# A language-model tower on one core: three instruction streams merged anew for each engine

## The chip, the cores and the metric

The kernel runs on one core of one Trainium2 chip. The metric is the device time of one execution in microseconds (us). The engines are PE (TensorE, the matrix engine, with its weight loads shown as PEld), DVE (VectorE), ACT (ScalarE), POOL (GpSimd) and SP (the queue that issues DMAs). Each engine runs its own instructions strictly in the order in which they are written, and waits on semaphores for the others.

## The reference

128 sequences of 128 tokens pass through an embedding, an attention block and a transformer block with a mixture of experts. All arithmetic is in fp32.

```
h = W.T[x], zero where x == 0                                   # 128 x 128 x 192
h = h + attn0(layernorm(h))                                     # 12 heads of 16
y = layernorm(h); z = ln(y, g1, b1)
x = y + attn1(z)                                                # 12 heads of 16
x = x + gelu(x @ mlp_w1 + b) @ mlp_w2 + b                       # 192 -> 768 -> 192
xm = ln(x, g2, b2); comb = softmax of the top 2 of 4 gate logits
out = h + x + sum over e of comb[e] * (gelu(xm @ w1[e] + b1[e]) @ w2[e] + b2[e])
```

All four experts are computed for every token and weighted with comb, which is zero for two of them.

## The kernel before

The 128 sequences are cut into 32 groups of four (T = 4, 512 tokens). The weights stay in SBUF. For each group there is an attention part, a list of steps `ATT` for both layers (L = 0, 1), and a feed-forward part, a list `FFN` for five blocks (block 0 is the dense one, 1 to 4 the experts). The attention of group g + 1 is run beside the feed-forward of group g. So `drive` (L362) writes for each engine first the whole attention of group 0, then 31 times both parts merged by a string of A and F, and last the feed-forward of group 31 alone. The strings (`PE_ORDER`, `ACT_ORDER`, `DVE_ORDER`, `POOL_ORDER`, each its own) are written out by hand and fix the order of every engine's instructions. There are no loops on the chip; everything is unrolled. An engine that has nothing to do in a step skips it.

The steps that matter here, a digit pair behind a name being layer or block and index:

- `up b m` (PE L868 to L878, 5 matmuls of 512 columns into one of two PSUM banks U; ACT gelu L564 into `hid`). U has two banks, so `up` n waits for the gelu of n - 2.
- `down b t` (PE L1036, 6 fp32 matmuls, shown as 12, into the single bank DB; DVE adds DB into `xf`, L766 or L773). The next `down` waits for that add.
- `peak L t` (PE L944, 24 small score matmuls into A, DVE maximum L708). The same step then turns the maxima of t - 1 with three transposes into OB (L955), and DVE adds them to q (L715).
- `prob L t` (PE L969, scores again, transposed; ACT exp L539). The same step then does P times V of t - 1 into OB (L981), and DVE copies OB to `raw` (L722). `ctx` transposes `raw` (L987) and DVE scales it (L729, L732). A is one buffer, so each of these waits for the reader of the step before. OB is one bank too.
- `out L i` (PE L885 to L895, output projection; DVE adds it to the residual, L742).
- `stats 1`: DVE takes mean and variance (L635, L641), POOL makes two inverse roots, a_rs[0] for the layer norm and a_rs[1] for the two norms in a row (L449, L450, then one power over both, L453). `norm 1` (DVE, four instructions of L648, nx<-r) writes the normalised tokens, `turn 1` transposes them on PE (L900, L906), and `keep 1` (DVE, L648, r<-r) writes the once normalised residual.
- `sum e` (POOL, e = 0 to 3): L488 for e = 0, else L494 and L496, collects the experts' biases weighted with comb. It may run any time between `share` (DVE, comb ready, L828) and `total` (POOL L501, the last add before the store).

Around `norm 1` the order of each engine before is as follows. PE: out 0 0, out 0 1, down 2 0, up 3 1, down 2 1, turn 1. DVE: out 0 1, stats 1, down 2 0, norm 1, turn 1, keep 1. POOL: norm (L479), sum 0, stats 1, sum 1, sum 2, sum 3, v 1.

Of the kernel before, what the change touches and what calls it, by code (L numbers as in the profile page):

```python
# [11 lines left out]
P = 128  # L12
# [35 lines left out]

def ffn_steps():
    steps = [("up", 0, m) for m in range(MH)] + [("down", 0, t) for t in range(T)]  # L50
    steps += [("stats", 0, 0), ("norm", 0, 0), ("turn", 0, 0), ("up", 1, 0), ("gate", 0, 0), ("up", 1, 1), ("rank", 0, 0),
              ("up", 1, 2), ("share", 0, 0)] + [("up", 1, m) for m in range(3, MH)]
    for b in range(1, NB):
        for m in range(MH):
            steps += [("up", b + 1, m)] if b + 1 < NB else []
            steps += [("down", b, m)] if m < T else []
            steps += [("sum", 0, m)] if b == 1 and m < NEXP else []
            steps += [("total", 0, m - 1)] if b == NB - 1 and 0 < m <= T else []
    return steps
# [3 lines left out]
FFN = ffn_steps()  # L63


PE_ORDER = "FAFFFFFFAFAFAFAFAAAFFAFFFFAFFFAFAFFAFFAAFFAFFAAFAFAFAFFAFAFAFAAFFAFAAAFAAAFAAFAFAFFFAFAFFAAFFAFAAFAAFAFAFAFAFFFAAFFFA"
ACT_ORDER = "FAFAFFFFFFFFAFAFAAFAFFAAFFFAFAFAFFFFAAAAFAAFFAFFFAFFAAFAFFAFFFAAAAAFAAFAAFAFAFFFFFAAAFAFAFAAAFFAFAAFAAAFFAAFFAFAFFFFF"
DVE_ORDER = "FAFFFAFFFFAFAFFFAFAAFFAAFFAFAFAAAFFFFFAAAFFFAFAFFFFAAFFAAFAFFAAAFAAAFFAAFAAAFFAFAAFFFFAFFAAFAAFAFAFAFFAAFAFFAFAFAFAFF"
POOL_ORDER = "AFFFFFAAAAFFFAFAAAFAFFFAAAFAFFAAFAFAAFAFAAFAFAFFAFAAFFAFAFAFAFFAFFFFFAFFAFAFFAAFFFFAAAAAFAFFFAAFFFFFAAFFAAAFAFFAFAFFF"
assert all(o.count("A") == len(ATT) and o.count("F") == len(FFN) for o in (PE_ORDER, ACT_ORDER, DVE_ORDER, POOL_ORDER))  # L70


def tower(nc, x_ids, W, qk_w, v_w, qk_b, v_b, out_w, out_b, ln1_g, ln1_b, mlp_w1, mlp_b1, mlp_w2, mlp_b2,
# [6 lines left out]
    with ctx:  # L80
# [26 lines left out]
        A = ctx.enter_context(nc.psum_tensor("att", [P, J, 512], F32))  # L107

# [100 lines left out]
        ve_ready = sem("ve_ready", 2)  # L209
        rstd_ready = sem("rstd_ready", 2)  # L210
# [151 lines left out]
        def drive(eng, attention, feed_forward, order):  # L362

            for step in ATT:
                attention(0, *step)

            def both(g_att, g_ffn):
                a, f = iter(ATT), iter(FFN)
                for c in order:
                    if c == "A":  # L370
                        attention(g_att, *next(a))
                    else:
                        feed_forward(g_ffn, *next(f))

            for g in range(1, groups):
                both(g, g - 1)
            for step in FFN:
                feed_forward(groups - 1, *step)
# [3 lines left out]
        def _(pool):  # L382
# [43 lines left out]
            def attention(g, step, L, i):  # L426
# [9 lines left out]
                elif step == "stats":  # L436
# [9 lines left out]
                    else:  # L446
                        pool.wait_ge(nx_ready, count(nx_ready, g, 1))
                        apart(pool, g)
# [53 lines left out]

            drive(pool, attention, feed_forward, POOL_ORDER)


        @block.scalar
        def _(act):
            def attention(g, step, L, i):
# [26 lines left out]
                elif step == "prob" and i < T:  # L535
# [41 lines left out]
            drive(act, attention, feed_forward, ACT_ORDER)  # L577
# [3 lines left out]
        def _(dve):  # L581
# [73 lines left out]
            def attention(g, step, L, i):  # L655
# [3 lines left out]
                elif step == "stats" and L == 0:  # L659
                    dve.wait_ge(emb_in, count(emb_in, g, 16 * T))  # L660
                    dve.wait_ge(keep_ready, count(keep_ready, g, 1))
                    for t in range(T):
                        ins = dve.tensor_scalar(emb[:, t, :], emb[:, t, :], keep[:, t:t + 1], None, ALU.mult)
                    ins.then_inc(h0_ready, 1)
# [5 lines left out]
                elif step == "keep":  # L670
                    normalise(g, r0, r1, a_mv, a_rs[:, 0, :], rstd_ready, 2, x1_ready)
# [30 lines left out]
                elif step == "peak":  # L702
                    if i < T:
                        n = T * L + i
                        dve.wait_ge(s_done, count(s_done, g, n + 1))
                        if any_yet(topt_done, g, n - 1):
                            dve.wait_ge(topt_done, count(topt_done, g, n - 1))
                        dve.tensor_reduce(top[:, i % 2, :, :].rearrange("p c (j r) -> p j c r", j=J)[:, :, :, D],  # L708
                                          A[:, :, 0:CW].rearrange("p j (c n) -> p j c n", c=C),
                                          AX.X, ALU.max).then_inc(top_out, 1)  # L710
                    if i > 0:
                        n = T * L + i - 1
                        dve.wait_ge(topt_done, count(topt_done, g, n + 1))
                        mine = q[:, :, (i - 1) * P:i * P]
                        dve.tensor_tensor(out=mine, in0=OB[:, 0:CW].rearrange("p (c n) -> p c n", c=C), in1=mine,  # L715
                                          op=ALU.add).then_inc(q_less, 1)
                elif step == "prob" and i > 0:
                    n = T * L + i - 1
# [3 lines left out]
                    dve.tensor_copy(raw[:, (i - 1) % 2, :], OB[:, 0:CW]).then_inc(raw_out, 1)  # L722
# [108 lines left out]

            drive(dve, attention, feed_forward, DVE_ORDER)


        @block.tensor
        def _(pe):
# [72 lines left out]
            def attention(g, step, L, i):  # L909
# [23 lines left out]
                elif step == "peak":  # L933
                    if i < T:
                        if i == 0:
                            pe.wait_ge(k_out, count(k_out, g, C * (L + 1)))
                            pe.wait_ge(v_out, count(v_out, g, 2 * L + 2))
                        else:
                            pe.wait_ge(top_out, count(top_out, g, T * L + i))
                        tok = slice(i * P, (i + 1) * P)  # L940
                        for c in range(C):
                            for j in range(J):
                                rows = slice(SR * j, SR * (j + 1))
                                mm = pe.matmul(A[:, j, c * P:(c + 1) * P], q[rows, c, tok], k[rows, c, tok],  # L944
                                               start=True, stop=True)
                        mm.then_inc(s_done, 1)
                    if i > 0:
                        n = T * L + i - 1
                        pe.wait_ge(top_out, count(top_out, g, n + 1))
                        if i > 1:  # L950
                            pe.wait_ge(q_less, count(q_less, g, n))
                        elif any_yet(ctx_out, g, T * L):
                            pe.wait_ge(ctx_out, count(ctx_out, g, T * L))
                        for c in range(C):
                            mm = pe.transpose(OB[:, c * P:(c + 1) * P], top[:, (i - 1) % 2, c, :], ident[:, :])  # L955
                        mm.then_inc(topt_done, 1)
                elif step == "prob":
                    if i < T:
                        n = T * L + i
                        if i == 0:  # L960
                            pe.wait_ge(top_out, count(top_out, g, T * (L + 1)))
                        else:
                            pe.wait_ge(exp_done, count(exp_done, g, n))
                        pe.wait_ge(q_less, count(q_less, g, n + 1))
                        tok = slice(i * P, (i + 1) * P)
                        for c in range(C):
                            for j in range(J):
                                rows = slice(SR * j, SR * (j + 1))
                                mm = pe.matmul(A[:, j, c * P:(c + 1) * P], k[rows, c, tok], q[rows, c, tok],  # L969
                                               start=True, stop=True)  # L970
                        mm.then_inc(st_done, 1)
# [118 lines left out]
```

## Time and profile before

| what | value |
|---|---|
| time, median of 3 runs | 4595.4 us (4592.7 to 4606.23) |
| the profiled execution | 4600.5 us, its span 4598.8 us |
| PE busy | 92% of the span |
| PEld, DVE, ACT, POOL busy | 79%, 48%, 45%, 21% |
| mean granted PE clock | 0.965 |
| DVE maximum L708 | 1758 ns each, 256 of them |
| ACT exp L539, ACT gelu L564 | 1453 ns and 688 ns each |
| ACT table load (between gelu and exp) | 1283 ns each |

PE is busy nearly all the time. The span is made of an opening (weights, the attention of group 0), 31 nearly equal periods of 139.05 us (from 2002.43 to 2141.48 us for one of them, by the start of the first norm), and the last feed-forward. A granted clock of 1.0 is 2.4 GHz, 0.5 is 1.2 GHz.

### The profile page before, as it was taken

To read this page: it belongs to the slowest core of one execution; us is meant where nothing else is said; L and a number is where in the kernel's file an instruction comes from. 1 tells how busy PE (TensorE), PEld (TensorE's weight loads), DVE (VectorE), ACT (ScalarE), POOL (GpSimd) and SP (SyncE) were. 2 spreads that over 40 slices of the span, in tenths; PEclk is the share of its full clock that TensorE was granted. 3 is DMA by queue.
4 is the path that set the end of the run, shared out by engine and by line. 5 is a ranking of instruction groups with operands and counts; after the bars stand their busy time and mean duration, and the time that the engine had idled before them with its cause. 6 is when DMAs were issued, how large, how long until landed. Compare 5 with 4: busy or idle time off the path is not lost.

```text
span 4598.8 us, 90861 instructions
## 1 busy us (share of the span) xinstructions
PE 4249.5 (92%) x38260; PEld 3632.9 (79%) x38260; DVE 2230.3 (48%) x4846; ACT 2055.8 (45%) x2584; POOL 952.0 (21%) x855
## 2 busy tenths in 40 slices
PE   5899999999999999999999999999999999999998
PEld 4687778787778777778877787887787887788777
DVE  4444544545544545544445545445445455444451
ACT  1344454444445444444444444444454444444442
POOL 1121221221221221221211212212212212212211
PEclk8799999999999999999999999999999999999999
DMA  3000000000000000000000000000000000000000
GB/s 86 5 8 4 5 8 8 8 8 2 7 8 8 8 8 2 8 8 8 8 8 1 8 8 8 8 4 6 8 8 8 8 3 6 8 8 8 8 1 8
DMA packets 40374, 40.43 MB, mean 9 GB/s; under 512 B 12064, under 2 KB 36512, under 8 KB 39968
## 3 DMA queue, kind: packets, MB, share of 16 engines
q1 hardware_dynamic: 33824, 22.03, 1.7%
q0 software_dynamic: 6144, 12.59, 1.0%
q8 instruction: 303, 4.96, 0.5%
q14 instruction: 103, 0.84, 0.1%
HBM read 22.02 MB, written 12.58 MB: 8 GB/s over the span
## 4 chain that ended last, share of the span: by engine, by line
PE 80%; DVE 10%; issue 5%; POOL 4%; ACT 1%; SPq 0%; DMA 0%; DVEq 0%; POOLq 0%; ACTq 0%
PE db L1036 23%; PE u L868 6%; PE att L944 5%; PE att L969 5%; PE u L872 5%; DVE nx L648 5%; PE u L878 5%; PE u L869 5%; PE u L875 5%; PE ob L981 4%; PE ob L955 2%; PE att L900 2%; PE ob L987 2%; DVE top L708 2%; PE att L906 1%
## 5 line engine op out<-in xcount | busy, mean ns | idle before, releaser
L1036 PE MATMUL db<-w,hid 128*128 128x192 f32 x7680 | 1383.5, 330 | 39.3 <-DVE xf L766 32.0
L1036 PEld LDWEIGHTS db<-w,hid 128*128 128x128 f32 x7680 | 1247.4, 190 | 111.6 <-DVE xf L766 51.4
L564 ACT ACTIVATE hid<-u,b 128x512 f32<-128x512 f32 x960 | 648.6, 688 | 866.5 <-PE u L878 864.2
L708 DVE TENSOR_REDUCE top<-att 128x12 f32<-128x1536 f32 x256 | 450.1, 1758 | 268.7 <-PE att L944 268.7
L539 ACT ACTIVATE prob<-att 128x1536 f32<-128x1536 f32 x256 | 372.0, 1453 | 400.8 <-PE att L969 399.8
L868 PE MATMUL u<-fa,w_hi 128*128 128x512 f32 x960 | 449.8, 469 | 12.6 <-ACT fa L554 10.6
L501 POOL TENSOR_TENSOR xf<-xf,eb 128x192 f32<-128x192 f32 x128 | 75.6, 591 | 1614.7 <-DVE xf L773 1614.7
L872 PE MATMUL u<-fa,w_hi 128*128 128x512 f32 x960 | 390.1, 406 | 0.0
L878 PE MATMUL u<-fa,w_tail 128*128 128x512 f32 x960 | 387.9, 404 | 0.0
L869 PE MATMUL u<-fa,w_lo 128*128 128x512 f32 x960 | 387.1, 403 | 0.0
L875 PE MATMUL u<-fa,w_tail 128*128 128x512 f32 x960 | 385.3, 401 | 0.0
L722 DVE COPY raw<-ob 128x384 f32<-128x384 f32 x256 | 142.8, 558 | 488.2 <-PE ob L981 488.2
L773 DVE SCALAR_TENSOR_TENSOR xf<-db,comb,xf 128x192 f32<-128x192 f32 x512 | 211.0, 412 | 317.3 <-PE db L1036 316.8
L546 ACT ACTIVATE nx<-nx 128x256 f32<-128x256 f32 x128 | 53.4, 417 | 660.4 <-DVE nx L648 591.2
L900 PE MATMUL att<-ident,nx 128*128 128x128 f32 x512 | 94.7, 317 | 215.9 <-DVE nx L648 214.5
L944 PEld LDWEIGHTS att<-k,q 32*128 32x128 f32 x6144 | 199.3, 190 | 105.2 <-issue 67.2
L944 PE MATMUL att<-k,q 32*128 32x128 f32 x6144 | 248.5, 292 | 18.0 <-DVE top L708 15.4
L900 PEld LDWEIGHTS att<-ident,nx 128*128 128x128 f32 x512 | 71.5, 161 | 231.0 <-DVE nx L648 211.8
L969 PE MATMUL att<-q,k 32*128 32x128 f32 x6144 | 246.8, 290 | 3.1 <-ACT prob L539 3.1
L868 PEld LDWEIGHTS u<-fa,w_hi 128*128 128x128 f32 x960 | 186.4, 194 | 75.8 <-issue 47.9
L648 DVE TENSOR_SCALAR nx<-r,a_mv,a_rs 128x192 f32<-128x192 f32 x128 | 210.8, 1705 | 68.1 <-POOL a_rs L453 68.1
L564 ACT ACT_TABLE_LOAD x188 | 241.2, 1283 | 3.3
(188 smaller groups left out, 7205.6 us busy)
## 6 DMA issues: line engine op xcount, KB each, us to landing
out<-xf SPq DMA_DIRECT2D x128, 96.0 KB, 1.6
w<-in_exp_w SPq DMA_DIRECT2D x4, 576.0 KB, 9.7
emb<-in_table,idx POOLq DMA_INDIRECT x128
hid<-in_exp_w SPq DMA_DIRECT2D x4, 384.0 KB, 4.0
hid<-in_exp_w SPq DMA_DIRECT2D x8, 192.0 KB, 4.3
w<-in_mlp_w SPq DMA_DIRECT2D x1, 576.0 KB, 7.0
idx<-in_ids SPq DMA_DIRECT2D x32, 2.0 KB, 1.6
hid<-in_qk_w SPq DMA_DIRECT2D x2, 192.0 KB, 5.3
```

What stands on the lines that cost most here:

```text
L539: act.activation(prob[:, i % 2, :, :], A[:, :, 0:CW], ACT.Exp, scale=SCALE).then_inc(exp_done, 1)
L564: act.activation(hid[:, b % 2, i, :], U[u % 2][:, :], ACT.Gelu, bias=b1[:, b, i:i + 1]).then_inc(gelu_done, 1)
L648: ins = dve.tensor_scalar(dst[:, t, 0:E], src[:, t, 0:E], mv[:, t, 0:1], rs[:, t:t + 1], ALU.subtract, ALU.mult)
L708: dve.tensor_reduce(top[:, i % 2, :, :].rearrange("p c (j r) -> p j c r", j=J)[:, :, :, D], A[:, :, 0:CW].rearrange("p j (c n) -> p j c n" ...
L868: pe.matmul(dst, w.hi[:, cols], x[0][:, :], start=True, stop=False)
L869: pe.matmul(dst, w.lo[:, cols], x[0][:, :], start=False, stop=False)
L872: pe.matmul(dst, w.hi[:, cols], x[1][:, :], start=False, stop=False)
L875: pe.matmul(dst, w.tail[:, cols], x[2][:, :], start=False, stop=False)
L878: return pe.matmul(dst, w.tail[:, cols], x[3][:, :], start=False, stop=True)
L944: mm = pe.matmul(A[:, j, c * P:(c + 1) * P], q[rows, c, tok], k[rows, c, tok], start=True, stop=True)
L969: mm = pe.matmul(A[:, j, c * P:(c + 1) * P], k[rows, c, tok], q[rows, c, tok], start=True, stop=True)
L1036: mm = pe.matmul(dst, hid[:, b % 2, m, tok], w2[b][:, m, :], start=(m == 0), stop=(m == MH - 1))
```

## The change

It has five parts.

1. `FFN` is split into a stream of `up` steps (with stats, norm, turn, gate, rank, share) and one of `down` steps (with sum and total). Each engine's string now has A, U and D, and all four strings are new.
2. `peak` is split into `peak` and `less` (the transposes and the add to q), `prob` into `prob` and `pv` (P times V and the copy). Within the attention their order is as before, but the other streams' steps may now stand between them. Nothing in their work changes; `SIDE` is a view of OB.
3. `stats 1` on POOL computes a_rs[1] first and then a_rs[0], in two additions and two powers of 4 columns instead of two additions and one power of 8. `norm 1` waits for the first, `keep 1` for the second.
4. The embedding's mask is one multiplication of 128x768 by a broadcast `keep` instead of four of 128x192 by a column.
5. `drive` runs 32 times through the string, and a stream that is used up is skipped. So the last feed-forward is no longer in the order of `FFN` but in that of the string without its A.

Work per group is otherwise the same. Around `norm 1` the orders are now as follows. PE: out 0 0, out 0 1, up 3 2, up 3 3, up 3 4, up 3 5, down 2 0, turn 1. DVE: out 0 0, down 1 3, out 0 1, stats 1, norm 1, turn 1, keep 1. POOL: norm, sum 0, sum 1, sum 2, sum 3, stats 1, v 1.

PE's order at the end of layer 1 was: prob 1 4 (P times V of t = 3), down 4 0, ctx 1 3, down 4 1. It is now: down 4 0, pv 1 3, ctx 1 3, down 4 1.

```diff
-        steps += [("peak", L, t) for t in range(T + 1)]
         for t in range(T + 1):
-            steps += [("prob", L, t)] + ([("ctx", L, t - 1)] if t else [])
+            steps += ([("peak", L, t)] if t < T else []) + ([("less", L, t - 1)] if t else [])
+        for t in range(T + 1):
+            steps += ([("prob", L, t)] if t < T else []) + ([("pv", L, t - 1), ("ctx", L, t - 1)] if t else [])
...
+def up_steps():
+    steps = [("up", 0, m) for m in range(MH)] + [("stats", 0, 0), ("norm", 0, 0), ("turn", 0, 0)]
+    steps += [("up", 1, 0), ("gate", 0, 0), ("up", 1, 1), ("rank", 0, 0), ("up", 1, 2), ("share", 0, 0)]
+    steps += [("up", 1, m) for m in range(3, MH)]
+    return steps + [("up", b, m) for b in range(2, NB) for m in range(MH)]
+
+def down_steps():
+    steps = []
+    for b in range(NB):
+        for t in range(T):
+            steps += [("down", b, t)] + ([("sum", 0, t)] if b == 1 else []) + ([("total", 0, t)] if b == NB - 1 else [])
     return steps
...
+AHEAD = 0
+PE_ORDER = "UAUUUAUUUUDDDAADAAAAUAUUAUUUUAUUAAAUAADAADUDDAAUAAAUUAAADAUAUDADAUDUAAAUUUUDAAAUAAAAUADADADAAADAAUUAADUAADAAADAAAUADADADDADAADDAD"
...
+POOL_ORDER = "DADUAAUDAAAAUUADAAUAUADAAUUAUUAADDUADAAAAAADDDADAAUAADADUADAAUDDUUAUUDAAAUAADUUUAAUAUAAUDAAUUAAUAAUDADDAAAUAAADUUDUDDAAUUAAAUADAA"
...
+            a = iter([(g,) + step for g in range(groups) for step in ATT])
+            u = iter([(g,) + step for g in range(groups) for step in UPS])
+            d = iter([(g,) + step for g in range(groups) for step in DOWNS])
+            for _ in range(len(ATT) + AHEAD):
+                attention(*next(a))
+            for _ in range(groups):
                 for c in order:
+                    step = next({"A": a, "U": u, "D": d}[c], None)
+                    if step is not None:
+                        (attention if c == "A" else feed_forward)(*step)
...
-                        pool.tensor_scalar(a_ve[:, 0, :], a_mv[:, :, 1], EPS, None, ALU.add)
-                        pool.tensor_scalar(a_ve[:, 1, :], a_mv[:, :, 1], 1.0 + EPS, EPS * EPS, ALU.mult,
-                                           ALU.add).then_inc(ve_ready, 1)
-                        pool.wait_ge(ve_ready, count(ve_ready, g, 2))
-                        pool.tensor_tensor(out=a_rs[:, :, :], in0=a_ve[:, :, :], in1=mhalf[:, :, :],
-                                           op=ALU.pow).then_inc(rstd_ready, 1)
+                        for part, mul, add in ((1, 1.0 + EPS, EPS * EPS), (0, 1.0, EPS)):
+                            if part == 0:
+                                pool.wait_ge(nx_ready, count(nx_ready, g, 1))
+                            apart(pool, g)
+                            pool.tensor_scalar(a_ve[:, part, :], a_mv[:, :, 1], mul, add, ALU.mult, ALU.add).then_inc(ve_ready, 1)
+                            pool.wait_ge(ve_ready, count(ve_ready, g, 3 - part))
+                            pool.tensor_tensor(out=a_rs[:, part, :], in0=a_ve[:, part, :], in1=mhalf[:, part, :],
+                                               op=ALU.pow).then_inc(rstd_ready, 1)
...
-                    for t in range(T):
-                        ins = dve.tensor_scalar(emb[:, t, :], emb[:, t, :], keep[:, t:t + 1], None, ALU.mult)
-                    ins.then_inc(h0_ready, 1)
+                    dve.tensor_tensor(out=emb[:, :, :], in0=emb[:, :, :], in1=keep[:, :].unsqueeze(2).to_broadcast([P, T, E]),
+                                      op=ALU.mult).then_inc(h0_ready, 1)
```

## Rows read from the trace of the kernel before

**Rows 1.** The page, part 1: busy us (share of the span) and instructions of each engine.
```profile
PE 4249.5 (92%) x38260; PEld 3632.9 (79%) x38260; DVE 2230.3 (48%) x4846; ACT 2055.8 (45%) x2584; POOL 952.0 (21%) x855
```

**Rows 2.** Windows, one period: length, PE, PEld, DVE, ACT, POOL busy, clock, DMA, GB/s.
```profile
2000.00:2139.00 139.00, 130.58 (x1193) 111.68 (x1193) 68.73 (x149) 64.55 (x81) 29.60 (x27) 0.98 0.02 7
```

**Rows 3.** Waits of PE, 200 to 4460 us: line waited for, us in total, times, longest.
```profile
PE att L900 <- DVE nx L648: 196.6, 31, 6.4
PE db L1036 <- DVE xf L766: 29.8, 60, 3.3
...
PE att L944 <- DVE top L708: 7.5, 31, 0.2
PE db L1036 <- DVE xf L773: 5.5, 30, 0.2
```

**Rows 4.** Timeline of one period around norm 1: start us, us, engine, line, operation [idle before].
```profile
2058.27 0.56 DVE L742 TENSOR_TENSOR r<-att,r 128x384 f32<-128x384 f32 x1 [0.46 <-PE att L895]
...
2060.50 0.23 POOL L449 TENSOR_SCALAR a_ve<-a_mv 128x4 f32<-128x4 f32 x1 [32.49 <-DVE a_mv L641]
...
2061.07 1.67 POOL L453 TENSOR_TENSOR a_rs<-a_ve,mhalf 128x8 f32<-128x8 f32 x1
...
2062.70 1.47 POOL L494 TENSOR_TENSOR n<-eb,comb 128x768 f32<-128x768 f32 x1
2062.84 6.76 DVE L648 TENSOR_SCALAR nx<-r,a_mv,a_rs 128x192 f32<-128x192 f32 x4 [2.13 <-POOL a_rs L453]
...
2069.66 1.11 PE L900 MATMUL att<-ident,nx 128*128 128x128 f32 x4 [6.37 <-DVE nx L648]
```

**Rows 5.** The same four instructions in the opening, where no sum runs; and all of them.
```profile
127.15 1.25 DVE L648 TENSOR_SCALAR nx<-r,a_mv,a_rs 128x192 f32<-128x192 f32 x4 [2.43 <-POOL a_rs L453]
...
L648 DVE TENSOR_SCALAR nx<-r,a_mv,a_rs x128: 373/1630/1958, 127.2 to 4438.6; 128x192 f32<-128x192 f32 x128
```

**Rows 6.** Windows in and behind the stall (columns as in rows 2).
```profile
2064.00:2070.00 6.00, 0.34 (x2) 0.34 (x3) 5.60 (x4) 0.36 (x1) 5.69 (x5) 0.78 0.00 0
2070.00:2072.00 2.00, 2.00 (x10) 1.90 (x9) 0.56 (x1) 0.99 (x3) 1.92 (x2) 0.50 0.00 0
2072.00:2076.00 4.00, 4.00 (x15) 3.19 (x14) 2.31 (x7) 1.66 (x4) 2.74 (x2) 0.73 0.00 0
```

**Rows 7.** Timeline, steps of PE at full clock: two up in a row, down, P times V, up.
```profile
2088.19 0.39 PE L868 MATMUL u<-fa,w_hi 128*128 128x512 f32 x1
...
2089.34 0.39 PE L868 MATMUL u<-fa,w_hi 128*128 128x512 f32 x1
...
2100.83 2.11 PE L1036 MATMUL db<-w,hid 128*128 128x192 f32 x12
2102.87 0.95 PE L969 MATMUL att<-q,k 32*128 32x128 f32 x24
2103.75 0.86 PE L981 MATMUL ob<-prob,val 128*32 128x128 f32 x24
...
2104.54 0.50 PE L868 MATMUL u<-fa,w_hi 128*128 128x512 f32 x1
2104.68 0.56 DVE L722 COPY raw<-ob 128x384 f32<-128x384 f32 x1 [5.34 <-PE ob L981]
...
2105.80 0.49 PE L987 MATMUL ob<-ident,raw 128*128 128x128 f32 x3
```

**Rows 8.** Timeline, a power over 4 columns on POOL (layer 0).
```profile
2138.68 1.04 POOL L444 TENSOR_TENSOR a_rs<-a_ve,mhalf 128x4 f32<-128x4 f32 x1
```

**Rows 9.** Timeline of the last feed-forward: POOL's sum beside a DVE add, and a down behind a down.
```profile
4543.90 1.48 POOL L494 TENSOR_TENSOR n<-eb,comb 128x768 f32<-128x768 f32 x1
...
4544.47 0.42 DVE L773 SCALAR_TENSOR_TENSOR xf<-db,comb,xf 128x192 f32<-128x192 f32 x1 [5.71 <-PE db L1036]
...
4587.95 2.22 PE L1036 MATMUL db<-w,hid 128*128 128x192 f32 x12 [0.51 <-DVE xf L773]
```

**Rows 10.** Timeline, the four mask multiplications.
```profile
2135.69 1.01 DVE L663 TENSOR_SCALAR emb<-emb,keep 128x192 f32<-128x192 f32 x4 [5.39 <-DMA emb<-in_table,idx]
```

More of the change, by code:

```diff
@@ L46, in attention_steps @@
     return steps + [("hand", 1, 0)]
[L49 to L58, printed above, removed]
+def up_steps():
[3 more added lines that the diff above has]
+    return steps + [("up", b, m) for b in range(2, NB) for m in range(MH)]
@@ L360, in count_in, with drive @@
             return sum(32 if pieces[j][0] == "tail" else 16 for j in range(i % STAGES, i + 1, STAGES))
[L362 to L368, printed above, removed]
[L369 to L378 removed]
+        def drive(attention, feed_forward, order):
+            a = iter([(g,) + step for g in range(groups) for step in ATT])
[4 more added lines that the diff above has]
+            for _ in range(groups):
+                for c in order:
+                    step = next({"A": a, "U": u, "D": d}[c], None)
+                    if step is not None:
+                        (attention if c == "A" else feed_forward)(*step)
         @block.gpsimd
@@ L534, in attention @@
                                    scale=back[:, 0:1]).then_inc(kback_out, 1)
-                elif step == "prob" and i < T:
+                elif step == "prob":
                     act.wait_ge(st_done, count(st_done, g, T * L + i + 1))
@@ L702, in attention @@
                 elif step == "peak":
[L703 to L718, printed above, removed]
+                    n = T * L + i
+                    dve.wait_ge(s_done, count(s_done, g, n + 1))
+                    if any_yet(topt_done, g, n - 1):
+                        dve.wait_ge(topt_done, count(topt_done, g, n - 1))
+                    dve.tensor_reduce(top[:, i % 2, :, :].rearrange("p c (j r) -> p j c r", j=J)[:, :, :, D],
+                                      A[:, :, 0:CW].rearrange("p j (c n) -> p j c n", c=C),
+                                      AX.X, ALU.max).then_inc(top_out, 1)
+                elif step == "less":
+                    dve.wait_ge(topt_done, count(topt_done, g, T * L + i + 1))
+                    mine = q[:, :, i * P:(i + 1) * P]
+                    dve.tensor_tensor(out=mine, in0=SIDE, in1=mine, op=ALU.add).then_inc(q_less, 1)
+                elif step == "pv":
+                    n = T * L + i
                     dve.wait_ge(pv_done, count(pv_done, g, n + 1))
@@ new lines, in attention @@
+                    if i == 0:
+                        pe.wait_ge(k_out, count(k_out, g, C * (L + 1)))
+                        pe.wait_ge(v_out, count(v_out, g, 2 * L + 2))
+                    else:
+                        pe.wait_ge(top_out, count(top_out, g, T * L + i))
+                    tok = slice(i * P, (i + 1) * P)
+                    for c in range(C):
+                        for j in range(J):
+                            rows = slice(SR * j, SR * (j + 1))
+                            mm = pe.matmul(A[:, j, c * P:(c + 1) * P], q[rows, c, tok], k[rows, c, tok],
+                                           start=True, stop=True)
@@ new lines, in attention @@
+                    mm.then_inc(s_done, 1)
+                elif step == "less":
+                    n = T * L + i
+                    pe.wait_ge(top_out, count(top_out, g, n + 1))
+                    if i > 0:
+                        pe.wait_ge(q_less, count(q_less, g, n))
+                    elif any_yet(ctx_out, g, T * L):
+                        pe.wait_ge(ctx_out, count(ctx_out, g, T * L))
+                    for c in range(C):
+                        mm = pe.transpose(SIDE[:, c, :], top[:, i % 2, c, :], ident[:, :])
+                    mm.then_inc(topt_done, 1)
+                elif step == "prob":
+                    n = T * L + i
+                    if i == 0:
+                        pe.wait_ge(top_out, count(top_out, g, T * (L + 1)))
+                    else:
+                        pe.wait_ge(exp_done, count(exp_done, g, n))
+                    pe.wait_ge(q_less, count(q_less, g, n + 1))
+                    tok = slice(i * P, (i + 1) * P)
+                    for c in range(C):
+                        for j in range(J):
+                            rows = slice(SR * j, SR * (j + 1))
+                            mm = pe.matmul(A[:, j, c * P:(c + 1) * P], k[rows, c, tok], q[rows, c, tok],
+                                           start=True, stop=True)
+                    mm.then_inc(st_done, 1)
+                elif step == "pv":
+                    n = T * L + i
+                    pe.wait_ge(exp_done, count(exp_done, g, n + 1))
+                    if i == 0:
+                        pe.wait_ge(q_less, count(q_less, g, T * (L + 1)))
+                    else:
+                        pe.wait_ge(ctx_out, count(ctx_out, g, n))
+                    for c in range(C):
+                        for j in range(J):
+                            mm = pe.matmul(SIDE[SR * j:SR * (j + 1), c, :], val[:, i, J * c + j, :],
+                                           prob[:, i % 2, j, c * P:(c + 1) * P], start=True, stop=True)
+                    mm.then_inc(pv_done, 1)
```

79 lines of the change are left out of this document (15 added, 64 removed).

## The prediction

> **What bounds the kernel now.** I read the busy shares first: PE is busy 92% of the span, no other engine much over half of that [rows 1]. In one whole period it is busy 130.6 of 139 us, at a clock of 0.98 [rows 2]. So time can come back only from PE's idle 8 us per period, from its slow clock, or from PE's own work. PE's waits, read next, say where the idle time is: 196.6 us in 31 waits of 6.3 us, one in each period, are for DVE's norm of layer 1 (L648), and all the other waits together are some 60 us, half of them for the dense block's chain of downs [rows 3], which the change leaves in its order.
>
> The timeline around one such wait shows why it is long [rows 4]. The last output projection ends at 2058.0. DVE's add starts at 2058.27, POOL gets the variance at 2060.50, its power ends at 2062.74, and then four DVE instructions take 6.76 us together. In the opening the same four take 1.25 us [rows 5]. What differs is POOL: in the period it has gone on to its sums (L494 and L496, 1.47 and 1.8 us each) at 2062.70, in the opening it has none to do. One DVE instruction takes about as long as one of POOL's (median 1630 ns, least 373 [rows 5]), so each seems to be held until POOL's current instruction ends. PE had 5.3 us of other work behind the projection (down, up, down) and then stood still for 6.37 us.
>
> The stall has a second price. PE comes back at a granted clock of 0.50 (1.2 GHz) until 2072 and at 0.73 on average from 2072 to 2076, busy throughout [rows 6]. Lost work is 0.34 x 0.5 + 2 x 0.5 + 4 x 0.27 = 2.25 us.
>
> **The change part by part.**
>
> *The sums on POOL move ahead of stats 1.* They now start when comb is ready, some 30 us before norm 1, and need 1.5 + 3 x 3.3 = 11.4 us. So POOL is idle when the variance comes, and norm 1 should take its 1.25 us [rows 5].
>
> *The two inverse roots.* The first power is over 4 columns, 1.04 us [rows 8], instead of 1.67. With POOL's addition at 2060.50 and 0.3 us to the power, norm 1 could start at 2061.95 on the old time axis, instead of 2062.84, and end at 2063.2. The second addition and power (0.2 and 1.04 us) now run beside the norm, which no row shows. Lower bound 0. Upper bound, if each holds a DVE instruction like the sums do: the norm ends about 64.2. I take 0, because either way it is covered by what follows; uncovered it would cost 1 us.
>
> *PE's cover.* Behind the projection PE now has four ups and a down: an up behind another kind of step takes 1.26 us (2104.54 to 2105.80), behind an up 1.15, a down 2.04 [rows 7]. That is 1.26 + 3 x 1.15 + 2.04 = 6.75 us, to 2064.75. The tokens are there at 2063.2, at worst 2064.2. The stall of 6.34 us goes wholly, and with it the slow clock. What is late next here is nothing: the next wait (qk behind turn) has one up between as before.
>
> Of this the Trainium skill has a rule that speaks against the change: GPSIMD Engine Reference, Specifications, has GpSimd's SBUF interfaces shared with VectorE, with contention for VectorE instructions in a two-port mode or with two SBUF inputs. By it the second power would hold the norm, and so would POOL's residual add the new mask multiplication. Both stay within the cover above, so the sum is the same by it.
>
> *The sums in their new place* run beside DVE's work of the probability stage of layer 0, about 10 instructions: adds from PSUM, copies of OB, reciprocals. The nearest row is an add from PSUM beside a sum, 0.42 us, not held [rows 9]. Bounds 0 and 1.3 us each; I take 0, since the row is the same kind of instruction.
>
> *The merged order.* I went through PE's 111 steps in order and asked for each wait what stands between its trigger and it. Most pairs keep at least as much cover. Tight ones: peak 0 3 waits for the maximum of peak 0 2, with less and one up between, about 0.2 us late, where peak 0 2 is 0.2 late now [rows 3], so nothing changes; prob 0 3 and pv 0 3 wait for exps that come behind two table loads and two gelus on ACT, each just in time. From the start of prob 0 1, ACT needs about 1.0 us until its exp starts, then 1.45 + 1.28 + 2 x 0.64 + 1.28 + 1.45, together 7.75 (the durations of the table of the profile). PE has up to prob 0 3 two rounds of scores and P times V (0.88 + 0.79 each), three ups (1.26 + 1.26 + 1.15) and two short transposes of about 0.4 each: 7.8 [rows 7]. These two could be up to 0.4 late. One pair is plainly worse: ctx 1 3 now stands directly behind pv 1 3. The copy starts 0.93 us after P times V does and takes 0.56, so ctx could start 1.55 us after it, while P times V fills only 0.79 [rows 7]: a new wait of 0.76 us. In return the 0.18 us wait of down 4 1 for the add of down 4 0 goes [rows 3].
>
> *Fewer changes of kind.* PE's string has 17 runs of ups where it had 21. The first up of a run costs 0.11 us more than the rest [rows 7], so 4 x 0.11 = 0.44 us per period comes back. Bounds 0 and twice that.
>
> *The mask.* Four multiplications take 1.01 us [rows 10]; one over 768 columns I put at 0.9 to 1.2 us by the other two-input rows. DVE has over a microsecond of room before norm 0: nothing. Uncovered it costs at most 0.2 us.
>
> A second rule bears on this. VectorE: DVE Perf Modes, "Why tensor_tensor can't do 2x_2P or 4x", has an fp32 tensor_tensor at one element per cycle, where a tensor_scalar may do two. By it the single instruction takes an estimated 0.8 us and a fixed part, no gain over the 1.01 us. The sum stays.
>
> *The last feed-forward.* In the new string without its A, four downs follow directly on a down where there was an up before (2 1, 2 2 and 2 3 to 3 0, 3 2 to 3 3). Each costs 0.51 us [rows 9]: 2.0 us in all. The opening gains 0.6 us by the shorter power.
>
> **The sum**, against the profiled execution's 4600.5 us (its span is 4598.8, the rest lies around it): stall -196.6; clock 31 x 2.25 = -70; runs of ups 31 x 0.44 = -14; wait of down -5.5; new wait of ctx 31 x 0.76 = +23.6; end +2.0; opening -0.6. Together -261, so 4339 us. The profiled execution is 5 us over the median of the runs, so I say 4337 us, a gain of 5.6%.
>
> **Rivals.**
>
> *A, a new wait takes part of the place (chance 0.17).* Among 111 steps one or two pairs come out 2 to 3 us late, where I find them just in time; the exps behind two table loads are the likeliest. Each 2.5 us cost 31 x 2.5 = 78 us, and if PE's clock falls behind it, 70 more. Times 4415 to 4490. For it: the two just-in-time pairs. Against it: each is an exp at a known duration, with at most half a microsecond of error.
>
> *B, norm 1 is slow for a reason of its own (0.04).* Then it stays 6.76 us and ends at 2068.7, against PE's 2064.75: a stall of 3.95 us instead of 6.34, with the slow clock kept. Gain 31 x 2.4 = 74 us, less about 4 for the rest: some 4530. Against it: 1.25 us in the opening [rows 5].
>
> *C, the sums hold DVE in the probability stage of layer 0 (0.05), slower.* DVE's ten instructions there each wait 1.3 us for POOL: 13 us per period, of which PE's cover hides a few. From 8.4 us per period on (261 / 31) this outweighs the gain; at 10 us the time is 4337 + 310 = 4647. For it: the place where norm 1 was held is just such a meeting. Against it: the row of the add [rows 9].
>
> *D, nothing changes (0.03).* New waits happen to make up for the old: 4585 to 4605.
>
> The forecast has 0.71, with 4290 to 4400 as its own range: at the low end without the wait of ctx and with the runs' double worth (-23.6 - 14 and some 8 for other small waits), at the high end with 2 us of small waits per period (+62). The range that holds 8 in 10 reaches into A: 4290 to 4430. A measurement of this kernel can tell about 0.3% from no change, 14 us. Faster than that: 0.92 (forecast, A, B), within it 0.03, slower 0.05.
>
> **What would show it.** Right: L648 nx<-r at about 1.25 us for four in every period, the wait of L900 for it below 10 us in total, a granted clock of 1.00 from the projection to turn 1, a new row of PE ob L987 waiting for DVE raw L722 of about 0.75 us x 31, a period of 130.6 us. Wrong: L900 still waiting over 1 us a period (cover too short), DVE instructions of 1.5 us beside L494 or L496 (C), waits of L969 or L981 for L539 over 0.5 us each (A), or a clock under 1.00 where PE never stood still.

## The result, and the profile after

The changed kernel takes 4333.0 us (median of 4 runs, 4329.6 to 4334.1), the kernel before 4594.1 us (4 runs). The ratio is 0.9425, with a 95% interval from 0.9408 to 0.9443: 5.7% faster. The prediction was 4337 us.

The page of the changed kernel: busy shares, then the chain that ended last.

```profile
span 4331.4 us, 90765 instructions
PE 4163.3 (96%) x38260; PEld 3593.0 (83%) x38260; DVE 2060.8 (48%) x4750; ACT 2054.9 (47%) x2584; POOL 966.1 (22%) x887
...
PE 86%; DVE 5%; issue 5%; POOL 3%; ACT 1%; SPq 0%; DMA 0%; DVEq 0%; POOLq 0%; ACTq 0%
```

PE has the same 38260 matmuls. The span is 267.4 us shorter. Of these, 86 us are PE's busy time, which fell from 4249.5 [rows 1] to 4163.3, and 181 us are its idle time. DVE's busy time fell by 169 us, and nearly all of that is one group, as the next fence shows. PE's waits between 200 and 4200 us (line waited for, us in total, times, longest):

```profile
PE db L1030 <- DVE xf L762: 29.8, 60, 3.3
PE ob L981 <- DVE raw L718: 20.4, 30, 0.7
PE u L864 <- ACT fa L554: 10.3, 30, 0.3
PE u L896 <- DVE n L648: 9.1, 31, 0.4
PE att L939 <- DVE top L706: 7.5, 31, 0.2
```

Two forms of L648 over the whole run (least, median and longest ns):

```profile
L648 DVE TENSOR_SCALAR nx<-emb,a_mv,a_rs x128: 370/374/380, 66.9 to 4111.9; 128x192 f32<-128x192 f32 x128
L648 DVE TENSOR_SCALAR nx<-r,a_mv,a_rs x128: 370/375/383, 123.0 to 4173.6; 128x192 f32<-128x192 f32 x128
```

Against [rows 3]: the 196.6 us of waits for norm 1 are gone, the chain of downs stands where it stood (29.8), and one wait is new, ctx (L981) for the copy of P times V (L718), 0.68 us in each period. Against [rows 5]: nx<-r takes 375 ns, where its median was 1630. The timeline around norm 1:

```profile
2076.96 0.20 POOL L451 TENSOR_SCALAR a_ve<-a_mv 128x4 f32<-128x4 f32 x1 [17.47 <-DVE a_mv L641]
2077.24 1.02 POOL L453 TENSOR_TENSOR a_rs<-a_ve,mhalf 128x4 f32<-128x4 f32 x1
...
2078.37 1.25 DVE L648 TENSOR_SCALAR nx<-r,a_mv,a_rs 128x192 f32<-128x192 f32 x4 [1.49 <-POOL a_rs L453]
2078.62 1.03 POOL L453 TENSOR_TENSOR a_rs<-a_ve,mhalf 128x4 f32<-128x4 f32 x1
2079.17 2.11 PE L1030 MATMUL db<-w,hid 128*128 128x192 f32 x12
...
2081.12 0.60 PE L896 MATMUL att<-ident,nx 128*128 128x128 f32 x4
```

POOL waited 17.47 us for the variance instead of coming to it from a sum. Its second power (2078.62 to 2079.65) lies wholly beside the norm and does not hold it. The norm ends at 2079.62, and PE turns to it at 2081.12: 1.5 us of room, as the prediction had it (2063.2 against 2064.75).

One whole period of the changed kernel (length, PE, PEld, DVE, ACT and POOL busy, clock), to be held against [rows 2]:

```profile
2005.74:2135.78 130.04, 127.57 (x1193) 110.28 (x1193) 63.24 (x147) 64.51 (x82) 30.03 (x27) 1.00 0.03 8
```

From the first to the last hand-over (DVE's first subtraction from fa) there are 31 periods: 139.40 us on average before, 130.65 after, 8.75 us less.

### The profile page after: what moved, and what is told of

Its sections match the earlier page's. It is cut to its first block, busy times and chain, and to the rows that moved or that the text cites. A ratio compares the mean times of both kernels' runs of the same rounds, so it can differ in the third digit from the quotient of the medians.

```text
span 4331.4 us, 90765 instructions
## 1 busy us (share of the span) xinstructions
PE 4163.3 (96%) x38260; PEld 3593.0 (83%) x38260; DVE 2060.8 (48%) x4750; ACT 2054.9 (47%) x2584; POOL 966.1 (22%) x887
## 4 chain that ended last, share of the span: by engine, by line
PE 86%; DVE 5%; issue 5%; POOL 3%; ACT 1%; SPq 0%; DMA 0%; DVEq 0%; POOLq 0%; ACTq 0%
PE db L1030 27%; PE u L864 6%; PE att L939 5%; PE att L963 5%; PE u L868 5%; PE u L874 5%; PE u L871 5%; PE u L865 5%; PE ob L975 5%; PE ob L981 2%; PE ob L950 2%; DVE top L706 2%; PE att L896 1%; POOL r L464 1%; PE att L891 1%
## 5 line engine op out<-in xcount | busy, mean ns | idle before, releaser
L864 PE MATMUL u<-fa,w_hi 128*128 128x512 f32 x960 | 428.0, 446 | 12.6 <-ACT fa L554 10.6
L868 PE MATMUL u<-fa,w_hi 128*128 128x512 f32 x960 | 385.2, 401 | 0.0
L718 DVE COPY raw<-ob 128x384 f32<-128x384 f32 x256 | 142.8, 558 | 404.7 <-PE ob L975 404.7
L864 PEld LDWEIGHTS u<-fa,w_hi 128*128 128x128 f32 x960 | 182.4, 190 | 76.6 <-issue 42.4
L963 PEld LDWEIGHTS att<-q,k 32*128 32x128 f32 x6144 | 198.7, 189 | 55.0 <-issue 45.9
L725 DVE RECIPROCAL rinv<-ob 128x12 f32<-128x12 f32 x256 | 59.6, 233 | 364.2 <-PE ob L981 364.2
L868 PEld LDWEIGHTS u<-fa,w_hi 128*128 128x128 f32 x960 | 182.2, 190 | 53.1 <-DVE fa L750 11.8
L975 PE MATMUL ob<-prob,val 128*32 128x128 f32 x6144 | 223.8, 279 | 1.7 <-DVE nx L728 1.6
```

What stands on the lines that cost most here:

```text
L864: pe.matmul(dst, w.hi[:, cols], x[0][:, :], start=True, stop=False)
L868: pe.matmul(dst, w.hi[:, cols], x[1][:, :], start=False, stop=False)
L975: mm = pe.matmul(SIDE[SR * j:SR * (j + 1), c, :], val[:, i, J * c + j, :], prob[:, i % 2, j, c * P:(c + 1) * P], start=True, stop=True)
```

## The experiments

Theory: POOL's sums (L494, L496) hold DVE's norm; the move of the sums ahead of stats 1, the shorter power and PE's longer cover each take part of the stall, and the slow clock goes with the stall. Rivals: the norm was slow for a reason of its own; it was PE's new order alone.

The runs were made on different chips, and beside the experiments the kernel before took 4600 to 4606 us (medians) instead of 4594. So mostly ratios are compared, and a time "beside the 4594" is a ratio times the 4594.1 us of the result.

**The sums ahead of stats 1, in the kernel before.** Only POOL's string changes (old above, new below, around stats 1):

```diff
-POOL: norm 0, sum 0, stats 1, sum 1, sum 2, sum 3, v 1
+POOL: norm 0, sum 0, sum 1, sum 2, sum 3, stats 1, v 1
```

> The kernel before, with one change: on POOL the sums 1 to 3 stand ahead of stats 1 instead of behind it; PE, DVE and ACT keep their old orders. Theory (norm 1 is slow because POOL's sums run beside it): the four instructions of L648 (nx<-r) take 1.25 us together, the norm ends 0.8 us after PE runs out of work, so PE's wait for it falls from 6.3 to about 0.8 us per period and the slow clock behind it goes. Period 139.05 - 5.5 - 2.25 = 131.3 us, time about 4352 us. Rival (norm 1 is slow for a reason of its own): L648 stays at 1.6 us each, time about 4594. Rival (the gain came from PE's new order, not from POOL's): at most half of the gain here, above 4460.

Measured: ratio 0.9527 (0.9508 to 0.9545), so 4377 us beside the 4594 of the result. PE's wait for norm 1 in 31 periods (200 to 4290 us), and L648:

```profile
PE att L900 <- DVE nx L648: 26.0, 31, 0.9
```

```profile
L648 DVE TENSOR_SCALAR nx<-r,a_mv,a_rs x128: 371/375/381, 125.1 to 4232.6; 128x192 f32<-128x192 f32 x128
```

Both fall as the theory has them: 375 ns, and 0.84 us of wait per period where 0.8 was expected. PE, DVE and ACT kept their orders, so both rivals fall: this one string brings more than four fifths of the gain (0.0473 of 0.0575). But the time is 25 us over the 4352 expected, and that part was a miss. I had expected no slow clock without the stall, and there is one:

```profile
604.00:605.00 1.00, 1.00 (x10) 1.00 (x10) 0.26 (x2) 0.00 (x0) 0.00 (x0) 1.00 0.00 0
605.00:606.00 1.00, 1.00 (x4) 0.77 (x4) 0.86 (x5) 0.00 (x0) 0.00 (x0) 0.53 0.07 16
606.00:607.00 1.00, 1.00 (x7) 0.35 (x5) 0.72 (x4) 0.00 (x0) 0.00 (x0) 0.50 0.00 0
607.00:608.00 1.00, 1.00 (x20) 1.00 (x24) 0.00 (x0) 0.69 (x1) 0.00 (x0) 0.50 0.00 0
608.00:609.00 1.00, 1.00 (x14) 0.73 (x11) 0.29 (x1) 0.00 (x0) 0.00 (x0) 0.76 0.00 0
```

These are windows of 1 us (PE's busy time is the second number, the granted clock the third from the end). PE is busy without a gap, and its clock falls to 0.50 (1.2 GHz) for some 3.4 us, which loses 1.7 us of work. Here it happens just behind the gate, 20 matmuls with 4 columns each. Counting falls of the clock in windows of 2 us from 330 to 3990 us gives 23 here, in 28 periods, with 39 us of lost work in all. In the 8 us up to each of them PE idled at most 0.3 us. The changed kernel has 8 falls in the same stretch, 13 us lost. The kernel before has 30, 67 us lost: 26 of them behind its stall, and only 3 in the part of the period where all 23 lie here. So without the stall the falls near the gate became more frequent.

**The split of the inverse roots, in the kernel before.** The diff is that of the change at `stats` on POOL, with the counts of `ve_ready` and `rstd_ready`; the orders stay.

> The kernel before, with only the split of the two inverse roots on POOL (a_rs[1] first, then a_rs[0], each a power over 4 columns); all orders as before, so the sums still stand behind stats 1. Theory (the long sums hold DVE, the short second power does not): norm 1 runs beside the second power and is done before sum 1 starts, so PE's wait for it nearly goes; now keep 1 (L648, r<-r) meets the sums and takes about 6 us, DVE's add of down 2 1 comes late behind it, and PE waits about 3 us for it at down 2 2. Period about 133.5 to 135 us, time 4420 to 4470. Rival (any POOL instruction holds a norm): norm 1 is held into the sums and gains only the 0.9 us of the earlier start, time about 4566.

Measured: ratio 0.9811 (0.9793 to 0.983), 4507 us beside the 4594. The timeline, and the row of PE's waits from 200 to 4424 us:

```profile
2031.87 1.25 DVE L648 TENSOR_SCALAR nx<-r,a_mv,a_rs 128x192 f32<-128x192 f32 x4 [1.19 <-POOL a_rs L453]
2032.12 1.04 POOL L453 TENSOR_TENSOR a_rs<-a_ve,mhalf 128x4 f32<-128x4 f32 x1
2033.09 1.48 POOL L494 TENSOR_TENSOR n<-eb,comb 128x768 f32<-128x768 f32 x1
...
2035.70 5.94 DVE L648 TENSOR_SCALAR r<-r,a_mv,a_rs 128x192 f32<-128x192 f32 x4
...
2042.02 2.22 PE L1036 MATMUL db<-w,hid 128*128 128x192 f32 x12 [3.15 <-DVE xf L773]
```

```profile
PE db L1036 <- DVE xf L773: 103.3, 62, 3.2
```

Each wait came as expected. Norm 1 is free, so the rival (any POOL instruction holds a norm) falls. Keep 1 takes its place as the one that is held (5.94 us), and PE waits 3.15 us per period at down 2 2. The held instruction had moved by one step, and the stall with it. The time was a miss, some 40 us over the upper end that I had given. The clock accounts for most of it: 81 us of lost work from 330 to 3990 us, in 35 falls, more than before the edit (67). 26 of them stand behind the new wait, so a wait of half the length cost about as much clock.

**The sums behind stats 1, in the changed kernel.**

```diff
-POOL: norm 0, sum 0, sum 1, sum 2, sum 3, stats 1, v 1
+POOL: norm 0, sum 0, stats 1, sum 1, sum 2, sum 3, v 1
```

> The changed kernel, with one part undone: sums 1 to 3 again behind stats 1 on POOL. Theory: as the first power is short, norm 1 is done (1.25 us) before sum 1 starts; keep 1 meets the sums and takes 4 to 6 us, DVE runs late into down 2 1 and peak 1 0, PE waits about 1.3 us per period there, time about 4373 us (4340 to 4400). Rival (a place in POOL's order decides everything, as norm 1 is held again): norm 1 6.8 us, PE stands 4 us and comes back slow, time about 4525. Rival (sums hold nothing): 4333.

Measured: ratio 0.9547 (0.9528 to 0.9567), 4386 us beside the 4594; within the expected range. Norm 1 stays free and keep 1 is held, 6.51 us for four in the timeline:

```profile
2113.99 1.25 DVE L648 TENSOR_SCALAR nx<-r,a_mv,a_rs 128x192 f32<-128x192 f32 x4 [1.49 <-POOL a_rs L453]
2119.19 6.51 DVE L648 TENSOR_SCALAR r<-r,a_mv,a_rs 128x192 f32<-128x192 f32 x4
```

PE's wait for it, from 200 to 4100 us, is 0.97 us per period:

```profile
PE db L1030 <- DVE xf L769: 28.1, 29, 1.0
```

So in the changed kernel POOL's order is worth 1.3%. The other parts alone give most of the gain as well, since the split keeps the norm clear of the sums: the parts overlap, and their single gains do not add up. No run has PE's new order without either change on POOL, so what the longer cover buys alone is not shown.

That the time fell into the range was in part luck. The wait costs 31 x 0.97 = 30 us, and PE's busy time is 35 us above that of the changed kernel (4198.7 against 4163.3). Nearly all of that is the clock: 26 falls from 330 to 3990 us with 44 us lost, where the changed kernel has 8 and 13. All but one of the 26 lie 23 to 31 us into the period, some 55 us ahead of the new wait, in a stretch where PE's order is that of the changed kernel and PE is busy throughout. Two windows ahead of such a fall and in it:

```profile
1136.00:1138.00 2.00, 2.00 (x17) 1.82 (x16) 2.00 (x7) 1.32 (x2) 0.00 (x0) 1.00 0.00 0
...
1140.00:1142.00 2.00, 2.00 (x5) 1.61 (x6) 1.97 (x3) 0.00 (x0) 0.00 (x0) 0.50 0.03 8
```

**One power over 8 columns, in the changed kernel.** The split undone, all else as changed.

> The changed kernel with the two inverse roots again in one power over 8 columns. Theory: norm 1 ends 0.9 us later, at 0.6 us before PE needs it, so nothing changes: the ratio of the changed kernel, 0.9425. Rival (turn 1 had no room): a wait of PE for L648, ratio 0.946 or above.

> The changed kernel once more, unaltered, to stand beside the others on one chip. 0.9425 of the time before, as measured.

Measured on one chip: 0.942 (0.9405 to 0.9436) against 0.9409 (0.9393 to 0.9424) for the changed kernel itself. The difference cannot be told from nothing, and no wait of PE for norm 1 appears in the steady part. With POOL's sums out of the way, the split buys nothing here: it is covered.

**One up moved behind turn 1.** PE's order, and ACT's and DVE's with it:

```diff
-PE: out 0 1, up 3 2, up 3 3, up 3 4, up 3 5, down 2 0, turn 1, up 4 0, qk ...
+PE: out 0 1, up 3 2, up 3 3, up 3 4, down 2 0, turn 1, up 3 5, qk ...
...
-PE: pv 1 2, up 4 5, ctx 1 2, down 4 0, pv 1 3, ctx 1 3, down 4 1
+PE: pv 1 2, up 4 4, ctx 1 2, up 4 5, pv 1 3, down 4 0, ctx 1 3, down 4 1
```

> The changed kernel, with one up fewer ahead of turn 1 (three and a down, 5.6 us) and every later up of the group moved on by one place, so that layer 1 ends with pv 1 3, down 4 0, ctx 1 3, down 4 1; ACT and DVE follow. Theory (ctx 1 3 waits 0.76 us per period because nothing stands behind pv 1 3, and turn 1 has 1.5 us of room of which an up takes 1.15): the wait of L981 for L718 goes, turn 1 still does not wait, some 0.2 us of the wait of down 4 1 for down 4 0 comes back. Time 4333 - 31 x 0.56 = about 4316 us. Rival (turn 1 has no such room): a wait of PE for L648 of 0.5 us or more per period, time 4333 or above.

The ratio of 0.937 (0.935 to 0.9389) came without the changed kernel beside it, so the pair was measured again on one chip, five runs each.

> The changed kernel, unaltered, beside the next one on the same chip: ratio 0.9409 to 0.9425 as in its two earlier measurements.

> The kernel with the up moved behind turn 1, on the same chip as the changed one. Its first run had a ratio of 0.937, on another chip than the changed kernel's. Theory: 0.56 us less per period, ratio 0.003 to 0.004 below that of the changed kernel. Rival: the difference was one of chips, ratios equal within 0.0015.

Measured: 0.9402 (0.9388 to 0.9416) for the changed kernel, 0.9391 (0.9377 to 0.9405) with the up moved. The two intervals overlap, and the ratios differ by 0.0011, which is within the 0.0015 of the rival: so most of what the first run had shown (0.937) did not come from the edit. The times themselves do not meet (4327.9 to 4333.0 us against 4322.9 to 4326.2), so a gain is there, but of 0.1%, a third of what was expected. The new wait of L981 is gone, the wait of down 4 1 is back, and turn 1 still does not wait:

```profile
PE att L939 <- DVE top L706: 7.3, 30, 0.2
PE db L1030 <- DVE xf L769: 5.5, 30, 0.2
```

The mean period is 130.31 us against 130.54, 0.23 us less where I had said 0.56. A sum that fits is an estimate, no run shows its terms alone: 0.75 us of the ctx wait gone, 0.11 more for one more run of ups in PE's string, and 0.18 + 0.27 for the wait of down 4 1, since a wait costs more than its idle row (below). That gives 0.19 us less.

**The gate's matmuls spread over an up.** The gate's 20 matmuls stand in groups of five behind the first four matmuls of up 1 1. In the first of the two kernels peak 0 0 goes behind that up.

```diff
+                    def between(t):
+                        if t == 0:
+                            pe.wait_ge(dn_out, count(dn_out, g, T))
+                        mm = tokens_first(DB[:, t * NEXP:(t + 1) * NEXP], fa, t, wgate, 0, NEXP)
+                        if t == T - 1:
+                            mm.then_inc(gate_done, 1)
```

> The kernel with the up moved behind turn 1, and in addition the gate's 20 matmuls of 4 columns no longer in one piece of 2.2 us: five of them stand behind each of the first four matmuls of up 1 1, with peak 0 0 behind that. Theory (PE's clock falls to 0.50 for some 3.4 us in part of the periods right behind the gate, though PE never stands still, because the gate's matmuls keep the array nearly empty): the falls at the gate (8 in 28 periods of the changed kernel, 1.7 us of work each) go, time about 0.003 below the same kernel without this, ratio about 0.934. Rival (the falls have nothing to do with the gate): as many falls as before, same time or a little longer for the new neighbours.

> The kernel before with POOL's sums ahead of stats 1, and the gate's matmuls spread over up 1 1 as above. In that kernel without the spreading the clock falls behind the gate in 23 of 28 periods. Theory: the falls go, 31 x 0.85 x 1.7 = 45 us less, ratio about 0.943 instead of 0.9527. Rival: no change of the clock, ratio 0.953 or above.

Measured: 0.9424 (0.9408 to 0.944) for the first, with 9 falls of the clock where there were 8. That is no gain but a loss of 0.3% against the 0.9391 of the kernel without the spreading on the same chip. The second has 0.9487 (0.9471 to 0.9503), against 0.9527 on another chip, with 7 falls instead of 23. It lies between the theory (0.943) and the rival (0.953). That the chip makes the difference in falls is unlikely but not excluded: the kernel with the up moved has 8 on the one chip and 6 on the other.

So the falls became fewer in the one kernel and not in the other. By the mean period they begin 22 to 31 us into it in all these kernels, spread or not, which is where the value projection, the gate (26 to 28) and the first scores stand. In all but the kernel with 23 falls, one of the number is of another kind: it lies in the downs of block 0 behind a wait of PE, once in the run. In the changed kernel it is this one:

```profile
3715.28 3.78 PE L1030 MATMUL db<-w,hid 128*128 128x192 f32 x12 [3.27 <-DVE xf L762]
```

That the gate alone causes the others is not shown: spreading it did not move what was left. And the changed kernel with its sums behind stats 1 has 25 of them with the same order on PE, the gate in one piece, where the changed kernel has 7. The second kernel also gave back only 0.65 us per period (132.61 to 131.96), while its falls lost 27 us less, some 1.0 per period, so the spreading itself costs a little. What makes a period be hit stays open.

**What is held by the sums.** Two kernels, each run once, for their traces.

> The kernel before; the four instructions of norm 1 are scalar_tensor_tensor (token minus mean, times a_rs[1] as a second, broadcast SBUF input) instead of tensor_scalar, so that they have two tensors from SBUF and are no longer in the form that ran at 0.37 us for 192 columns. Question: is only the old form held by POOL's sums. If only the old form: about 0.3 to 0.4 us each, PE's wait under 1 us per period, time about 4370. If two SBUF inputs are held as well: 1.5 us or more each and a time about that of before.

Measured: four norms as scalar_tensor_tensor take 1.41 us in the opening, where no sum runs, and are held in the periods just the same; PE's wait (199.9 us from 200 to 4460 us) and the time (4619.7 us, beside 4602.6) stay. Two SBUF inputs are no way out.

```profile
126.87 1.41 DVE L649 SCALAR_TENSOR_TENSOR nx<-r,a_mv,a_rs 128x192 f32<-128x192 f32 x4 [2.43 <-POOL a_rs L453]
```

```profile
L649 DVE SCALAR_TENSOR_TENSOR nx<-r,a_mv,a_rs x128: 414/1629/1959, 126.9 to 4458.0; 128x192 f32<-128x192 f32 x128
```

> The kernel before with sums 1 to 3 ahead of stats 1 on POOL and sum 1 held back until the first half of out 0 is in the residual, so that the sums run beside DVE's statistics (L635, one SBUF input, 0.34 us each) instead of beside the norm. If the sums hold every DVE instruction that reads SBUF: L635 takes 1.5 us or more each. If they hold only forms like the norm's: L635 stays at 0.34 us and the time is about that of before (stats 1 on POOL comes 8 us late, the stall stays for another reason).

Measured: 4678.3 us, 76 us slower than before where about the same was expected: POOL comes to stats 1 only when all sums are done, and PE waits up to 8.8 us for the norm where it had waited 6.4. The kernel was made for this stretch, where DVE works beside the sums (L496 and L498 in this kernel) without being held:

```profile
2095.97 1.48 POOL L496 TENSOR_TENSOR n<-eb,comb 128x768 f32<-128x768 f32 x1 [29.91 <-DVE r L744]
2096.30 0.56 DVE L744 TENSOR_TENSOR r<-att,r 128x384 f32<-128x384 f32 x1 [0.46 <-PE att L897]
2096.89 1.14 DVE L637 BATCH_NORM_STATS2 a_bn<-r 128x6 f32<-128x192 f32 x4
2097.53 1.83 POOL L498 TENSOR_TENSOR eb<-eb,n 128x768 f32<-128x768 f32 x1
```

```profile
L637 DVE BATCH_NORM_STATS2 a_bn<-r x128: 341/343/361, 123.4 to 4510.2; 128x6 f32<-128x192 f32 x128
```

The statistics read one tensor from SBUF and stay at 0.34 us; the add reads one from PSUM and one from SBUF and stays at 0.56. Held were the scalar_tensor_tensor with two tensors from SBUF, and the tensor_scalar from SBUF to SBUF. The Trainium skill, GPSIMD Engine Reference, Specifications, names contention for VectorE instructions in a two-port mode or with two SBUF inputs. On the three forms whose inputs decide it the traces agree; for the tensor_scalar they agree if it ran in a two-port mode, which no trace says. They also show the size, about the length of POOL's running instruction (1.47 or 1.8 us). In the period of [rows 4] the four held norms end at 2069.60 us, right behind the fourth of POOL's instructions beside them (2069.49):

```profile
2067.69 1.80 POOL L496 TENSOR_TENSOR eb<-eb,n 128x768 f32<-128x768 f32 x1
```

And they show an exception to be kept in mind: beside the powers of 4 columns the norm was not held at all.

## Why the prediction was right, point by point

- **The stall is POOL's doing.** Right, and shown: the kernel before with POOL's sums moved and nothing else has the norm at 375 ns.
- **The stall, -196.6 us.** Right. The row is gone; the only waits for nx that are left are in the opening.
- **The slow clock, -70 us.** Nearly right in size, and wrong in one point: it took the stall for the only cause of a slow clock. The cost behind the stall went, but the clock also falls where PE never stands still. Lost work from 330 to 3990 us went from 67 to 13 us; over all periods that is about 79 to 15, a gain of 64. I had named such a fall as a sign against me and given it no price. In the changed kernel what is left is 15 us, but in the kernel with POOL's sums alone moved it is over 40. No run says why the changed kernel has so few falls, so that this term came out near its size is in part luck.
- **The runs of ups, -14 us.** Of the 86 us that PE's busy time fell, 64 are the clock. The remaining 22 us hold this term and one that I had left out: a wait costs more than its idle row. In the kernel before, the down ahead of the stall and the next matmul start 8.48 us apart (2061.18 to 2069.66 [rows 4]), which is 6.37 of idle, the 1.95 of such a down without a wait, and 0.16 more. With 0.27 more for the wait of down 4 1 (as in the last feed-forward, below), and 3 us given back for the new waits, that is an estimated 10 us of the 22. It leaves about 12 for the runs of ups, near the 14, but no run isolates them.

```profile
2061.18 2.11 PE L1036 MATMUL db<-w,hid 128*128 128x192 f32 x12
```

- **The second power beside the norm, 0.** Right: four norms take 1.25 us beside it, as in the opening.
- **The sums in their new place, 0.** Right, so rival C did not come. The copies of OB, for one, pass beside them at their usual length:

```profile
2056.10 1.48 POOL L494 TENSOR_TENSOR n<-eb,comb 128x768 f32<-128x768 f32 x1
...
2056.74 0.56 DVE L718 COPY raw<-ob 128x384 f32<-128x384 f32 x1 [1.07 <-PE ob L975]
```

- **The new wait of ctx 1 3, +23.6 us.** Right: from the start of P times V to ctx it is 1.54 us, less the 0.79 of its own, so 0.75 us each.

```profile
2123.51 0.86 PE L975 MATMUL ob<-prob,val 128*32 128x128 f32 x24
...
2125.05 0.55 PE L981 MATMUL ob<-ident,raw 128*128 128x128 f32 x3 [0.68 <-DVE raw L718]
```

- **The pairs that were just in time.** Right: neither prob 0 3 nor pv 0 3 has a row among the waits, and rival A did not come.
- **The last feed-forward, +2.0 us.** The term was mis-sized: from its first up to the end it took 98.2 us and now takes 101.3, 3.1 more. The rows are the expected ones, seven waits of 0.51 us where there were three. But a down behind a waiting down starts 2.73 us after it (4301.85 to 4304.58), a down followed at once by the turn only 1.95 (2079.17 to 2081.12), so a wait costs about 0.78 us, not the 0.51 of its idle row. The two downs show where the difference lies: one without a wait behind it has 2.11 us of its own, of which the last 0.16 lie beside the next matmul; one in the chain of waits has 2.22, and none of it does.

```profile
4301.85 2.22 PE L1030 MATMUL db<-w,hid 128*128 128x192 f32 x12 [0.51 <-DVE xf L769]
4304.58 2.22 PE L1030 MATMUL db<-w,hid 128*128 128x192 f32 x12 [0.51 <-DVE xf L769]
```

- **The opening, -0.6 us.** It came out 0.8 us longer (179.1 to 179.9 us up to the first hand-over). Repeated runs of the same kernel put this at 177.9 to 181.4 us, so the term is below what the opening varies by.
- **The mask.** Right: 0.99 us instead of 1.01, hidden.

In sum, the profiled execution is 267 us shorter, where the forecast had 261, 8.75 us per period against 8.4 (261 / 31). The cause, the stall and the ctx wait were right, the last to 0.1 us per period. The clock was 6 us too much, PE's own work 8 us too little, and PE's idle time fell by 4 us more than the terms say (181 against 177). That the first two made up for each other was luck.

## What to carry to other kernels

Before you speed up a slow instruction on DVE, look at what POOL runs beside it: here four instructions of 0.37 us took 1.6 us each for the sake of sums that nobody waited for, and the cure was their place in POOL's queue. Move such work as far as its data allow, and check which instruction it meets in its new place, since the hold moves with it (norm 1, then keep 1). In a PE-bound kernel, lay PE's order against each wait's response time, and count a wait at its start-to-start cost, not at its idle row.

## What the runs showed of the hardware

- POOL's sums over 768 columns held a DVE tensor_scalar from SBUF to SBUF and a scalar_tensor_tensor with two SBUF inputs for about as long as POOL's instruction ran: the tensor_scalar took 375 ns alone and a median of 1630 beside the sums. They did not hold statistics from SBUF (0.34), an add from PSUM and SBUF (0.56) or a copy from PSUM (0.56). POOL's power over 4 columns (1.03 us) did not hold the tensor_scalar: four took 1.25 us beside it, as alone.
- PE's granted clock fell to 0.50 for some 3.4 us with at most 0.3 us of idle PE in the 8 us up to it. It did so 23 times in 28 periods of the kernel with only the sums moved, and 4 to 7 times in three runs of the changed one, in the stretch of the value projection, the gate and the first scores. Here in the changed kernel, two windows, ahead of it and in it:

```profile
728.00:731.00 3.00, 3.00 (x45) 2.96 (x43) 1.59 (x4) 0.69 (x1) 0.00 (x0) 1.00 0.01 3
...
732.00:733.00 1.00, 1.00 (x4) 0.81 (x3) 1.00 (x2) 0.00 (x0) 0.00 (x0) 0.50 0.00 0
```

What decides whether a period is hit is open. Two kernels with the same matmuls in the same order on PE, which differ only in where POOL's sums stand, have 7 and 25 such falls.
- A wait of PE costs more than its idle row: two downs with 0.51 us of idle between them start 2.73 us apart, where a down without a wait takes 1.95.
